# Criss-cross attention: the last stage's row mixing split into three parts of 32 partitions on four row tiles

**Profiler page.** One profiled execution on the slowest core, in us unless ns is written; L12 is line 12 of the kernel. 1 busy time (PEld: TensorE's weight loads), 2 busy tenths in 40 slices (PEclk: granted clock), 3 DMA queues, 4 the chain that ended last, 5 costly groups with the idle time before them and its releaser, 6 DMA issues.

```text
span 509.5 us, 11470 instructions; the slowest of 8 cores (504.7 to 509.5 us)
## 1 busy us (share of the span) xinstructions
PE 495.5 (97%) x3575; PEld 474.4 (93%) x3575; DVE 330.9 (65%) x525; ACT 198.1 (39%) x605; POOL 131.1 (26%) x129
## 2 busy tenths in 40 slices
PE   6899999979999999999999999999999999999997
PEld 3788888669999999999999999999999999999997
DVE  3789998587766666576666666555666666655562
ACT  4478887667777777421111111111111111111110
POOL 4457674754444400201101111111011101111000
PEclk9599999799999999999999999999999999999999
DMA  7997794625666669686776776767776777777333
GB/s 191 334 326 266 259 261 166 189 83 170 176 182 175 177 178 248 178 233 205 214 214 212 209 201 199 202 198 212 202 207 197 217 213 209 202 203 219 149 125 124
DMA packets 39753, 103.51 MB, mean 203 GB/s; under 512 B 5648, under 2 KB 11792, under 8 KB 39696
## 3 DMA queue, kind: packets, MB, share of 16 engines
q1 hardware_dynamic: 39696, 102.78, 68.3%
HBM read 80.35 MB, written 22.41 MB: 202 GB/s over the span
## 4 chain that ended last, share of the span: by engine, by line
PE 87%; DVE 5%; issue 4%; DMA 2%; SPq 1%; ACT 1%; DVEq 0%; ACTq 0%
PE bank L612 17%; PE bank L558 16%; PE bank L631 13%; PE bank L632 13%; PE bank L636 13%; PE bank L462 3%; PE bank L491 3%; PE bank L477 2%; PE bank L504 2%; PE bank L482 2%; PE bank L480 2%; DMA xa<-xt 2%; DVE q_rows L780 1%; DVE nmax_row L765 1%; DVE xa_hi L746 1%
## 5 line engine op out<-in xcount | busy, mean ns | idle before, releaser
L631 PE MATMUL bank<-mix_hi,w_v_hi 128*128 128x384 f32 x384 | 131.6, 343 | 0.0
L632 PE MATMUL bank<-mix_hi,w_v_lo 128*128 128x384 f32 x384 | 129.2, 336 | 0.0
L928 DVE SCALAR_TENSOR_TENSOR xo<-bank,bias_out,xo 128x384 f32<-128x384 f32 x96 | 59.1, 616 | 103.6 <-PE bank L636 102.8
L452 POOL TENSOR_TENSOR e_in<-e_in,factor_t 96x384 f32<-96x384 f32 x24 | 37.2, 1551 | 255.9 <-DMA e_in<-row_exps 229.2
L719 ACT COPY pt_rows<-bank 96x384 f32<-96x384 f32 x24 | 11.4, 476 | 212.4 <-PE bank L462 212.1
L558 PE MATMUL bank<-pt_cols,xc 128*128 128x96 f32 x768 | 91.3, 275 | 1.1 <-ACT pt_cols L703 0.5
L558 PEld LDWEIGHTS bank<-pt_cols,xc 128*128 128x128 f32 x768 | 88.3, 192 | 1.8 <-issue 1.7
L612 PEld LDWEIGHTS bank<-pt_rows,xr 96*128 96x128 f32 x768 | 88.9, 192 | 0.0
L612 PE MATMUL bank<-pt_rows,xr 96*128 96x96 f32 x768 | 88.9, 274 | 0.0
L912 DVE TENSOR_TENSOR mix_sum<-bank,mixed 128x384 f32<-128x384 f32 x96 | 79.0, 828 | 10.2 <-PE bank L612 5.2
L636 PE MATMUL bank<-mix_lo,w_v_hi 128*128 128x384 f32 x384 | 82.3, 335 | 0.0
(11 more groups left out here) (62 smaller groups left out, 513.0 us busy)
## 6 DMA issues: line engine op xcount, KB each, us to landing
xc<-x SPq DMA_DIRECT2D x96, 192.0 KB, 2.9
xr<-x SPq DMA_DIRECT2D x96, 192.0 KB, 6.3
xo<-xt SPq DMA_DIRECT2D x24, 768.0 KB, 7.6
out<-xo SPq DMA_DIRECT2D x23, 768.0 KB, 3.8
xa<-xt SPq DMA_DIRECT2D x22, 768.0 KB, 7.9
row_exps<-e_rows SPq DMA_DIRECT2D x24, 144.0 KB, 3.9
e_in<-row_exps SPq DMA_DIRECT2D x24, 144.0 KB, 5.6
xa<-xt SPq DMA_DIRECT2D x8, 192.0 KB, 5.5
```

Source lines behind the costliest of these rows:

```text
L631: nc.tensor.matmul(y, w_v[0][:, k, cols], mix_hi[g % 2][:, k, :], start=k == 0, stop=False)
L632: nc.tensor.matmul(y, w_v[1][:, k, cols], mix_hi[g % 2][:, k, :], start=False, stop=False)
L928: nc.vector.scalar_tensor_tensor(xo[g % 2][:, m, :], bank[C_Y[n % len(C_Y)]][:, 0:TOK], bias_out[:, m:m + 1], xo[g % 2][:, m, :], ALU.add, ...
```

**Old kernel.**

| | before |
|---|---|
| time, median of 3 runs | 510.12 us |
| profiled execution: time / span of its slowest core | 511.08 us / 509.5 us |
| granted clock of the cores in it | 0.980 to 0.993 |
| PE busy | 495.5 us (97%) |
| DVE / ACT / POOL busy | 330.9 / 198.1 / 131.1 us |
| chain that ended last: PE / DVE / issue / DMA | 87% / 5% / 4% / 2% |
| DMA, mean over the span | 203 GB/s |

**Task.**

```python
q = x @ Wq + bq; k = x @ Wk + bk; v = x @ Wv + bv      # 64, 64 and 512 channels
sv = einsum('bhwc,bgwc->bhwg', q, k)                   # keys in the same column, own pixel masked
sh = einsum('bhwc,bhuc->bhwu', q, k)                   # keys in the same row
a  = softmax(concatenate([sv, sh], axis=-1), axis=-1)
av, ah = a[..., :96], a[..., 96:]
y  = einsum('bhwg,bgwc->bhwc', av, v) + einsum('bhwu,bhuc->bhwc', ah, v)
out = gamma * y + x
```

**Change tried.** The 96 keys of a row are folded into three parts of 32 keys. The rows of x are loaded so that row r of a group lies on partitions 32r to 32r+31, with the three parts side by side in the free dimension; the exponentials are laid out alike, so that one transpose of 96 x 128 makes part i of all four rows (three transposes for a group, before four of 96 x 96). The mixing of a row becomes three accumulating matmuls of 32 partitions for each block of channels, and the four rows, on four row tiles with four banks, are issued in turn. The mixing of a group waits for all four adds of the group before. x rows are in two tiles of four rows, before in eight tiles of one.

```diff
-    e_in = [c.tensor(f"e_in{i}", [W, R, L]) for i in range(2)]
-    pt_rows = [c.tensor(f"pt_rows{i}", [L, TOK]) for i in range(2)]
+    xr = [c.tensor("xr0", [P, PARTS, C])]
+    e_in = [c.tensor(f"e_in{i}", [W, PARTS, R, STRIP]) for i in range(2)]
+    pt_rows = [c.tensor(f"pt_rows{i}", [P, PARTS, W]) for i in range(2)]
...
-            sp.dma_start(xr[n % XR][:, :], x[n]).then_inc(xr_loaded[n % XR], 16)
+            sp.dma_start(xr[g % 2][r * STRIP:(r + 1) * STRIP, :, :], x[n].rearrange("(i p) c -> p i c", i=PARTS)).then_inc(
+                xr_loaded[g % 2], 16)
...
-            for r in range(R):
-                last = turn(bank[C_PT][0:L, r * W:(r + 1) * W], e_in[g % 2][:, r, :], W)
+            for i in range(PARTS):
+                last = turn(bank[C_PT][:, i * W:(i + 1) * W], e_in[g % 2][:, i, :, :].rearrange("w r l -> w (r l)"), W)
             last.then_inc(p_rows_turned, 1)
...
+        def mix_part(g, r, i, k, rows, stop):
+
+            return nc.tensor.matmul(bank[C_Z[r]][:, k * W:(k + 1) * W], xr[g % 2][rows, i, k * P:(k + 1) * P],
+                                    pt_rows[g % 2][rows, i, :], start=i == 0 and k == 0, stop=stop,
+                                    skip_group_check=True)
+
         def mix_rows(g):
             pe.wait_ge(pt_rows_made, g + 1)
-            for r in range(R):
...
-                    pe.wait_ge(row_added, (g - 1) * R + r + 1)
-                n = g * R + r
-                pe.wait_ge(xr_loaded[n % XR], (n // XR + 1) * 16)
+            if g == 0:
...
+            else:
+                pe.wait_ge(row_added, g * R)
+            pe.wait_ge(xr_loaded[g % 2], (g // 2 + 1) * R * 16)
+            for i in range(PARTS):
                 for k in range(KC):
-                    last = nc.tensor.matmul(bank[C_Z[r]][:, k * W:(k + 1) * W], xr[n % XR][:, k * P:(k + 1) * P],
-                                            pt_rows[g % 2][:, r * W:(r + 1) * W], start=True, stop=True)
-                last.then_inc(row_mixed[r], 1)
+                    for r in range(R):
+                        last = mix_part(g, r, i, k, slice(r * STRIP, (r + 1) * STRIP), i == PARTS - 1)
+                        if i == PARTS - 1 and k == KC - 1:
+                            last.then_inc(row_mixed[r], 1)
```

More of the change, by code:

```diff
@@ L22 @@
 S = 3
+PARTS = 3
 CHUNK = 2
@@ L69, in criss_cross_attention @@
     XC = 8
-    XR = 2 * R
+    STRIP = P // R
     XA, HL, QR, PC = 6, 4, 4, 3
@@ L103, in criss_cross_attention @@
     q_rows = [a.tensor(f"q_rows{i}", [D, TOK]) for i in range(QR)]
-    e_rows = [a.tensor(f"e_rows{i}", [W, R, L]) for i in range(GR)]
+    e_rows = [a.tensor(f"e_rows{i}", [W, PARTS, R, STRIP]) for i in range(GR)]
     idle = a.tensor("idle", [P, 512], BF16)
@@ L132, in criss_cross_attention @@
     c = Place(nc, kq_at, free_at)
-    xr = [c.tensor(f"xr{i}", [W, C]) for i in range(R)]
+    xr = [c.tensor("xr0", [P, PARTS, C])]
     w_v = [c.tensor(f"w_v_{part}", [P, KC, C], FP32R) for part in ("hi", "lo")]
-    e_in = [c.tensor(f"e_in{i}", [W, R, L]) for i in range(2)]
-    pt_rows = [c.tensor(f"pt_rows{i}", [L, TOK]) for i in range(2)]
+    e_in = [c.tensor(f"e_in{i}", [W, PARTS, R, STRIP]) for i in range(2)]
+    pt_rows = [c.tensor(f"pt_rows{i}", [P, PARTS, W]) for i in range(2)]
     mix_hi = [c.tensor("mix_hi0", [P, KC, TOK], FP32R)]
     c = Place(nc, keep.offset, SBUF_END)
-    xr += [c.tensor(f"xr{i}", [W, C]) for i in range(R, XR)]
-    assert XR - R == S + 1 and 4 * C <= 2 * 4 * S * H
+    xr.append(c.tensor("xr1", [P, PARTS, C]))
+    assert PARTS == S and PARTS * STRIP == W
     c.offset = keep.offset + S * 4 * C + 2 * 4 * S * H
@@ L217, in criss_cross_attention @@
     e_in_loaded = sems("e_in_loaded", 2)
-    xr_loaded = sems("xr_loaded", XR)
+    xr_loaded = sems("xr_loaded", 2)
     p_rows_made = sem("p_rows_made")
@@ L322, in keep_exps @@
             sp.wait_ge(row_exps_made, g + 1)
-            sp.dma_start(e_scratch[g], e_rows[g][:, :, :].rearrange("w r l -> w (r l)")).then_inc(row_exps_kept, 16)
+            sp.dma_start(e_scratch[g], e_rows[g][:, :, :, :].rearrange("w i r l -> w (i r l)")).then_inc(row_exps_kept, 16)
         def load_w_v(k):
@@ L341, in load_row @@
                 sp.wait_ge(row_mixed[r], g - 1)
-            elif g == 1 and r < S:
-                wait_col_mixed(W - XC + (r - W) % XC)
-            sp.dma_start(xr[n % XR][:, :], x[n]).then_inc(xr_loaded[n % XR], 16)
+            elif g == 1 and r == 0:
+                for c in range(S):
+                    wait_col_mixed(W - XC + c)
+            sp.dma_start(xr[g % 2][r * STRIP:(r + 1) * STRIP, :, :], x[n].rearrange("(i p) c -> p i c", i=PARTS)).then_inc(
+                xr_loaded[g % 2], 16)
         def load_exps(g):
@@ L350, in load_exps @@
                 sp.wait_ge(p_rows_turned, g - 1)
-            sp.dma_start(e_in[g % 2][:, :, :].rearrange("w r l -> w (r l)"), e_scratch[g]).then_inc(
+            sp.dma_start(e_in[g % 2][:, :, :, :].rearrange("w i r l -> w (i r l)"), e_scratch[g]).then_inc(
                 e_in_loaded[g % 2], 16)
         early = ([lambda: load_exps(0)] + [lambda r=r: load_row(0, r) for r in range(R)]
-                 + [lambda: load_exps(1), lambda: load_row(1, S)])
+                 + [lambda: load_exps(1)])
         for i in range(2, GC):
@@ L364, in _ @@
                 early[i - EARLY]()
-        early[GC - EARLY]()
         def load_xo(g):
@@ L383, in store_out @@
                     sp.dma_start(out[g][:, k, :], xo[g % 2][:, k, :]).then_inc(stored[g % 2], 16)
-        for r in range(S):
+        for r in range(R):
             load_row(1, r)
@@ L451, in normalise_rows @@
                 pool.wait_ge(factor_t_made, 1)
-            nc.gpsimd.tensor_tensor(e_in[g % 2][:, :, :], e_in[g % 2][:, :, :],
-                                    factor_t[:, g * R:(g + 1) * R].unsqueeze(2).to_broadcast([W, R, L]),
+            nc.gpsimd.tensor_tensor(e_in[g % 2][:, :, :, :], e_in[g % 2][:, :, :, :],
+                                    factor_t[:, g * R:(g + 1) * R].unsqueeze(1).unsqueeze(3).to_broadcast([W, PARTS, R, STRIP]),
                                     ALU.mult).then_inc(p_rows_made, 1)
@@ L598, in _ @@
                       (3, within(turn_p_cols, 0, 1))])
+        def mix_part(g, r, i, k, rows, stop):
+            return nc.tensor.matmul(bank[C_Z[r]][:, k * W:(k + 1) * W], xr[g % 2][rows, i, k * P:(k + 1) * P],
+                                    pt_rows[g % 2][rows, i, :], start=i == 0 and k == 0, stop=stop,
+                                    skip_group_check=True)
         def mix_rows(g):
             pe.wait_ge(pt_rows_made, g + 1)
-            for r in range(R):
-                if g == 0:
-                    pe.wait_ge(*((col_scores_masked, GC), (col_kept[0], GC), (col_kept[1], GC), (col_scores_masked, GC))[r])
-                else:
-                    pe.wait_ge(row_added, (g - 1) * R + r + 1)
-                n = g * R + r
-                pe.wait_ge(xr_loaded[n % XR], (n // XR + 1) * 16)
+            if g == 0:
+                pe.wait_ge(col_scores_masked, GC)
+                pe.wait_ge(col_kept[0], GC)
+                pe.wait_ge(col_kept[1], GC)
+            else:
+                pe.wait_ge(row_added, g * R)
+            pe.wait_ge(xr_loaded[g % 2], (g // 2 + 1) * R * 16)
+            for i in range(PARTS):
                 for k in range(KC):
-                    last = nc.tensor.matmul(bank[C_Z[r]][:, k * W:(k + 1) * W], xr[n % XR][:, k * P:(k + 1) * P],
-                                            pt_rows[g % 2][:, r * W:(r + 1) * W], start=True, stop=True)
-                last.then_inc(row_mixed[r], 1)
+                    for r in range(R):
+                        last = mix_part(g, r, i, k, slice(r * STRIP, (r + 1) * STRIP), i == PARTS - 1)
+                        if i == PARTS - 1 and k == KC - 1:
+                            last.then_inc(row_mixed[r], 1)
         def project_v(g):
@@ L665, in exp_rows @@
                 row = g * R + r
-                last = nc.scalar.activation(e_rows[g][:, r, :], bank[A_S[g % len(A_S)]][0:W, r * L:(r + 1) * L], ACT.Exp,
+                last = nc.scalar.activation(e_rows[g][:, :, r, :],
+                                            bank[A_S[g % len(A_S)]][0:W, r * L:(r + 1) * L].rearrange("w (i l) -> w i l", i=PARTS), ACT.Exp,
                                             bias=nmax_row[:, row:row + 1], accum_out=sum_row[:, row:row + 1])
@@ L718, in keep_pt_rows @@
                 act.wait_ge(row_mixed[R - 1], g - 1)
-            nc.scalar.copy(pt_rows[g % 2][:, :], bank[C_PT][0:L, 0:TOK]).then_inc(pt_rows_made, 1)
+            nc.scalar.copy(pt_rows[g % 2][:, :, :], bank[C_PT][:, 0:PARTS * W].rearrange("p (i w) -> p i w", i=PARTS)).then_inc(pt_rows_made, 1)
         def keep_first_pt_rows(i):
```

**After the run.** The kernel now needs 1.1% less time.

The changed kernel takes 505.17 us (median of 4 runs, 502.95 to 507.21) against 510.03 us for the kernel before. The ratio is 0.9889, with a 95% interval of 0.986 to 0.9918: a gain of 1.1%, where 17 us (3.3%) had been forecast.

A forecast was written before the change was run, and what follows sets the result against it. TensorE was taken to bound the last stage. From 510 us, 0.8 us saved in each of 24 groups gave -19 us, and group 1's wait for adds about +2 us: 493 us predicted, range 480 to 530.

The forecast's parts named there:

- the forecast had 19: Last stage, all 24 groups: the net saving of 0.8 us a group adds up to -19 us.
- TensorE bounds the stage, so only its own occupancy counts.: Last stage: TensorE at nine tenths in every slice, no idle time before matmuls; holds while row adds stay hidden.
- The pace: 29 ns from record to record on four tiles: Row mixing: weight loads limit first, at 29 ns a record; 96 records take 2.8 us a group, before 3.7 us.
- full overlap: Row mixing: perfect overlap of four row tiles would be about 21 ns from record to record.
- The net gain of a group: 0.8 us.: Last stage: mixing 3.7 to 2.8 us, tiled mode adds about 0.2 us, three transposes save 0.08; net -0.8 us.
- The wait for the four adds: "about +2 us once".: Start of last stage: group 1 waits for group 0's four adds, 3.3 us formerly partly hidden; later adds run under projection.
- The rival that was named, 46 ns a record as the pace of issue and 530 us,: Row mixing: 46 ns is the issue pace whatever the tiles; 4.4 us, +0.8 us a group; slower by over 0.5%: 0.35.

**Why the prediction had the direction right and the size wrong.**

The change made the kernel faster by 4.9 us (510.03 to 505.17 us), where 17 us had been forecast. The steady gain of the last stage was real, 13.7 us where the forecast had 19. And 6.2 us were given back at the start of the stage, where the forecast had 2, because the splitting made two new waits there, one behind the other. These two terms make 9.5 of the 12.1 us that are missing. Another 1.1 us lie ahead of the stage, within what executions differ by, and 1.5 us between the mean of the cores' spans and the medians of the times.

**TensorE bounds the stage, so only its own occupancy counts.** Right for the steady part: the period of a group fell from 12.31 to 11.68 us on each core by what TensorE's own work lost. Its condition, that the adds of the rows stay hidden, did not hold at the start.

**The pace: 29 ns from record to record on four tiles, where one tile in the column scores had 85.** (A record is one half of a float32 matmul with its weight load.) The number was right, it was 28 ns; the reason given for it was not, so this was luck. The forecast took full overlap to be 85 / 4, about 21 ns, and then let the weight loads of all tiles follow one another at 30 ns each. In the trace the four records of a set, and their loads, start within 20 ns of each other, and the next set follows 112 ns later, the step of a single record before the change. The overlap of four is full, and 28 is 112 / 4. The 85 ns belong to weights of 96 columns, where the mixing has 128. That the overlap is needed was shown by issuing the same matmuls row after row, eight in turn on one tile: 66 ns each at full clock, 100 in the mean with the clock that fell, and 704 us. That neither streaming nor issue sets the step was shown by halving the columns of two thirds of the records, which left it at 112 ns, and by the starts within 20 ns. The Trainium skill, "TensorE: Matmul & The Clock Gate", "Measured speedup vs the span model", gives 3.07 times for four row tiles on matmuls of 512 columns. Here, with 96 columns, it is 4.0 (four records in 112 ns where one took 112). The same page, "Wait — 56ns, not 53.3ns?", says that matmuls, however small, don't start closer than about 25 ns. Records on different tiles start 7 ns apart here, so that figure is not where the 28 ns come from.

**The net gain of a group: 0.8 us.** This term was mis-sized; it was 0.62 (13.1 us in 21 periods). The mixing before was taken at 3.7 us, busy time over groups; from its start to the next line it is 3.54 us, since the last record's end runs under what follows. The tiled mixing is 2.87 us from start to start, 0.67 less: 24 sets of four in place of 32 records, each 112 ns, are 0.9 us, of which the 0.19 us named below are lost again. The step into the tiles takes 0.26 us after the last projection's start, before 0.17; three transposes are 0.03 us shorter than four, not 0.08. Over 24 groups the mis-sizing makes about 4 us; the rest of the difference between 19 and 13.7 is the saving of the first groups, which is counted with the start. The Trainium skill, "TensorEngine Tiling (Array Packing)", "Key Properties", says that a change of the tiling mode drains the engine. The trace agrees: 96 records at 28 ns are 2.68 us, but the next line starts after 2.87, 0.19 us on top, with 0.09 at the entry.

**The wait for the four adds: "about +2 us once".** This is the step that failed. The wait was sized fairly for itself: the mixing of the second group (group 1) starts 6.15 us after that of the first (group 0), where before it started 3.58 us after, so 2.6 us. But it was taken as if nothing followed from it and nothing else changed at the start. The low clock and a late load came on top, and a further limit stood behind them.

- The idle time lowered the clock. TensorE ran at a granted clock of 0.50 (1.2 of 2.4 GHz) for at least 9 us on the slowest core, and group 1's mixing took 5.45 us there instead of 2.93. From that mixing to the next it was 14.6 us in the mean of the cores, and 11.6 at full clock: 3.0 us. With idle matmuls in the wait the clock stayed up through 220 us on all cores and that mixing took 2.93 us, so idle time was the cause and not the tiled matmuls.
- Once the clock was kept up, the loading of instructions was the next limit. With 17 idle matmuls in the wait the kernel was no faster (505.2 us): TensorE halted 1.4 to 4.2 us inside the first projection, at a place where the program waits for nothing, and on each core went on 1.3 to 1.6 us after a 16 KB packet of instructions had landed. With 108 instructions fewer ahead of that place, but the same time on TensorE and the same data loaded, the halt was gone on all eight cores and the kernel took 499.99 us. The changed kernel itself has no such halt, and the idle matmuls are instructions too, 34 with their loads; how much of this limit the changed kernel would meet without the wait stays open. The splitting into parts had made 192 instructions of a group's mixing out of 64, and the two first mixings lie close together.
- The first mixing itself waits 1.3 us longer than before, mostly for the second load of exponentials, which reaches GpSimd 1.6 us later. This did not follow from the wait for the adds. With the transposes of that group put behind the mixing it came 1.1 us earlier again.

Why that load comes later was not tried. On core 4 the DMA engines moved 1591 packets in 200 to 212 us at a share of 0.83 before, so 100 ns a packet (12 us x 16 engines x 0.83 / 1591), and 1649 at a full share after, about 120 ns. The rows of x now go to 32 partitions each instead of 96; that this makes the packets slower is a guess.

**The rival that was named, 46 ns a record as the pace of issue and 530 us,** is refuted by the 28 ns and by the starts of four records within 20 ns. The forecast looked for its risk in the pace and not at the boundary between the stages.

The main cause of the outcome: TensorE's work for a group fell by 0.62 us, since four row tiles ran side by side in the time of one (13.7 us in all), and the stage's start lost 6.2 us of it to a wait for adds that were formerly hidden (2.6 us), to the low clock after it (3.0 us), and to a late load (1.3 us), less the 0.7 us that the faster mixing saved there. With the wait filled, the transposes of group 1 moved, and two of the three parts of group 1's mixing left out and their time filled, the kernel gained 1.9% instead of 1.1%. Of the 4.9 us by which its cores' spans are shorter in the mean than the changed kernel's, 3.3 lie at the start of the stage; 1.7 lie ahead of it, where executions differ. So about half of the 6.2 us could be had back there, and the rest stayed.

**What to carry to other kernels.**

When a change makes an engine wait once where it was gapless, price not the wait alone, but what follows: the clock in the stretch after it, and what the engine runs into when that is mended. A split into more and smaller instructions also costs the loading of instructions; look for idle time "issue" at a place without any wait, the same place on each core, and for a packet on the instruction queue just ahead of its end. When work is spread over tiles, read the starts of single records: an average of 28 ns can be four at once every 112. Fill a gap for an experiment, count the instructions that the filling adds, and if the time stays, look for the next limit behind it before giving up the theory.

**What the runs showed of the hardware.**

- Four row tiles of 32 partitions run fully side by side: four records (weight load and matmul) start within 20 ns, and the next four 112 ns later, half or all of 96 columns alike. One record of 96 partitions had the same 112 ns. The same records in runs of eight on one tile take 66 ns each at full clock.
- A TensorE that is busy all the time can still lose its clock: with the tiles used one after another the granted clock went between 1.00 and 0.50 (0.67 in a stretch of 9.8 us with 9.8 us busy). With four tiles side by side it stayed at 1.00 through the 21 steady periods.
- TensorE can stand still for want of instructions; the halts, the packets and the run with 108 instructions fewer point to it, and no run shows it more directly. In 100 us of the steady stage the instruction queue brought 10 packets of 16 KB to the changed kernel and 6 to the kernel before, and TensorE halted for 1.4 to 4.2 us until 1.3 to 1.6 us after such a packet had landed, while on core 4 the same DMA engines were full of data.
